# A gated cross-attention block: one set of norm factors for token tiles 8 to 15, and first score products split into high and low part

## The chip, the cores and the metric

The kernel runs on one core of one Trainium2 chip. The metric is the device time of one execution in microseconds (us). Three executions of the kernel before took 219.64, 219.65 and 219.75 us, the median is 219.65 us. Engines are named as in the profile: PE is TensorE, PEld its weight loads, DVE is VectorE, ACT is ScalarE, POOL is GpSimd, SP is SyncE.

## The reference

```python
x = x + jnp.tanh(g_xattn[0]) * xattn(ctx_1024, _layernorm(x, axis=-1))      # x: 2048 x 256, ctx: 1601 x 256
x = x + jnp.tanh(g_ffn[0]) * ffn(_layernorm(x, axis=-1), ...)
# xattn(enc, dec): a = softmax(enc @ dec.T over the 2048 tokens); return a.T @ enc
# ffn: one of 8 experts per token by argmax(xt @ gate_w + gate_b); (xt @ expert_w[e] + expert_b[e]) @ out_w + out_b
```

Only the head of the kernel matters here: the layer norm of x, its transpose y^T, and the scores, context rows by tokens. The norm is `(x - mean) / sqrt(var + 1e-5)` per token over 256 columns.

## The kernel before

The 2048 tokens are 16 tiles of 128 rows (NT = 16), the 1601 context rows are 13 tiles, 12 full ones and one of 65 rows. Every float32 operand of a large product is kept as two float16 tensors, a high half and a low half; a product is then three matmuls: high by high, high by low, low by high.

All engines run programs written out by hand; an engine takes its own instructions in the order of the code, and semaphores order engines against each other. The head of the program goes like this.

- SP and ACT issue the loads: x in five transfers (tiles 0 and 1, 2 and 3, then 4 to 7, 8 to 11, 12 to 15), the transposed context in three, then weights, context rows, and the four large transfers that fill `sorted_rows` in memory.
- DVE takes `bn_stats` and `bn_aggr` of each x tile. `scale(g)` turns four variances into factors: a reciprocal of ACT's square root (`root(g)`), a Newton step of four small instructions, and `nmr`, the negative mean times the factor. Between the small instructions stand the `bn_stats` of the next four tiles. There are four such sets (NX = 4 of XG = 4 tiles).
- `norm_tiles(g)` writes the normalised rows, two tiles on ACT and two on POOL, once `nmr_done` counts g + 1. POOL also splits the transposed context into high and low halves (`split_columns`).
- PE transposes two normalised tiles into one PSUM bank (`transposes(n)`, n = 0 to 7, bank 6 or 7 by turns). ACT copies the bank as the high half (`group_high`, `tr_hi_done`), DVE subtracts to get the low half (`group_low`, `tr_lo_done`).
- `first_scores(j, c)` makes the scores of context tile j (0 or 1) by chunk c of 512 tokens, which is the output of two groups n: six matmuls into bank 4j + c. DVE takes the maximum of each chunk of context tile 0 (`chunk_max`), then the maximum of the four (`smax`) and the bias (`nbias`); ACT takes the exponential of 2048 columns (line 537).
- PE then runs a loop over context tiles 2 to 11 (`scores`, 24 matmuls a tile). Tile j waits for the exponential of tile j - 2, as both use the same four banks.
- `keep_warm(n)` are transposes of the identity into a bank that nobody reads. They stand at the head (36) and behind the first two groups (20).

The order around the change is set by the code alone: no planner and no pool decides it.

Of the kernel before, what the change touches and what calls it, by code (L numbers as in the profile page):

```python
# [38 lines left out]
def bass_flamingo_gated_block(  # L39
# [33 lines left out]
    NX = NT // XG  # L73
    POOL_T = T - BANK
# [21 lines left out]
    with ExitStack() as stack:  # L96
# [123 lines left out]
        ps = stack.enter_context(nc.psum_tensor("ps", [P, 8, BANK], F32))  # L220
        C_BANKS, FOLD_BANKS, T_BANKS, G_BANK, R_BANK, BIAS_BANK = (7, 5), (2, 3, 4, 7), (6, 0), 1, 0, 4
# [51 lines left out]
        def group_io(n):  # L273

            src = ps[:, 6 + n % 2, :].rearrange("p (k c) -> p k c", k=KD)
            return src, [t[:, :, 2 * n * P:2 * (n + 1) * P] for t in (yT_hi, yT_lo)]
# [72 lines left out]
        def _(pool):  # L349
# [17 lines left out]
            def norm_tiles(g):  # L367

                pool.wait_ge(nmr_done, g + 1)
# [7 lines left out]
            split_columns(1, P)  # L377
            pool.wait_ge(ctxT_loaded[1], 16)
            for g in range(1, NX):
                norm_tiles(g)  # L380
                split_columns(g + 1, P)
            for j in range(NX + 1, 8):
                split_columns(j, P)
# [113 lines left out]
        def _(act):  # L497
# [4 lines left out]
            def root(g):  # L502
                act.wait_ge(stat2_done, XG * (g + 1))
                nc.scalar.activation(sd[:, XG * g:XG * (g + 1)], stat2[:, XG * g:XG * (g + 1), 1], ACT.Sqrt,
                                     bias=eps[:, 0:1]).then_inc(sd_ready, 1)

            def norm_tiles(g):

                act.wait_ge(nmr_done, g + 1)
# [129 lines left out]
        def _(dve):  # L639
            def aggregate(g):  # L640
                dve.wait_ge(stat6_done, XG * (g + 1))
                for i in range(XG * g, XG * (g + 1)):
                    nc.vector.bn_aggr(stat2[:, i, :], stat6[:, i, :]).then_inc(stat2_done, 1)

            def scale(g):

                w = slice(XG * g, XG * (g + 1))
                m = 5 * g

                def statistic(h):  # L650
                    if g + 1 < NX:
                        i = XG * (g + 1) + h
                        nc.vector.bn_stats(stat6[:, i, :], xt[:, i, :]).then_inc(stat6_done, 1)

                dve.wait_ge(sd_ready, g + 1)
                nc.vector.reciprocal(rs[:, w], sd[:, w]).then_inc(rs_done, 1)
                if g + 1 < NX:
                    dve.wait_ge(x_loaded[g + 1], 16)
                statistic(0)

                dve.wait_ge(rs_done, m + 1)
                nc.vector.tensor_tensor(newt[:, w], rs[:, w], rs[:, w], ALU.mult).then_inc(rs_done, 1)
                statistic(1)
                dve.wait_ge(rs_done, m + 2)
                nc.vector.scalar_tensor_tensor(out=newt[:, w], in0=stat2[:, w, 1], scalar=EPS, in1=newt[:, w],
                                               op0=ALU.add, op1=ALU.mult).then_inc(rs_done, 1)
                statistic(2)
                dve.wait_ge(rs_done, m + 3)
                nc.vector.tensor_scalar(newt[:, w], newt[:, w], -0.5, 1.5, ALU.mult, ALU.add).then_inc(rs_done, 1)
                statistic(3)  # L670
                dve.wait_ge(rs_done, m + 4)
                nc.vector.tensor_tensor(rs[:, w], rs[:, w], newt[:, w], ALU.mult).then_inc(rs_done, 1)
                if g + 1 < NX:
                    aggregate(g + 1)
                dve.wait_ge(rs_done, m + 5)
                nc.vector.scalar_tensor_tensor(out=nmr[:, w], in0=stat2[:, w, 0], scalar=-1.0, in1=rs[:, w],
                                               op0=ALU.mult, op1=ALU.mult).then_inc(nmr_done, 1)
# [5 lines left out]

            dve.wait_ge(x_first, 16)
            for i in range(XG):
                if i == 2:
                    dve.wait_ge(x_loaded[0], 16)
                nc.vector.bn_stats(stat6[:, i, :], xt[:, i, :]).then_inc(stat6_done, 1)
            aggregate(0)
            for g in range(NX):  # L690
                scale(g)
                if g:
                    group_low(2 * g - 2)
                    group_low(2 * g - 1)
# [5 lines left out]
            chunk_max(0)  # L700
            chunk_max(1)
            group_low(NG - 2)
            group_low(NG - 1)
# [314 lines left out]
        def _(pe):  # L1018
            def transposes(n):
                bank = ps[:, 6 + n % 2, :]  # L1020
# [12 lines left out]
                ins.then_inc(tr_ready, 1)  # L1033
# [19 lines left out]
            def first_scores(j, c):  # L1053

                pe.wait_ge(tr_hi_done, NG if j == 1 and c >= 2 else 2 * c + 2)
                pe.wait_ge(tr_lo_done, NG if j == 1 and c >= 2 else 2 * c + 2)
                pe.wait_ge(cT_ready, j + 1)
                ins = score_products(j, j, P, [c])
# [16 lines left out]
            keep_warm(20)  # L1075
            transposes(2)
            transposes(3)
            first_scores(0, 0)
            first_scores(1, 0)
            transposes(4)  # L1080
            transposes(5)
            first_scores(0, 1)
            first_scores(1, 1)
            transposes(6)
            transposes(7)
            first_scores(0, 2)
            first_scores(0, 3)
            first_scores(1, 2)
            first_scores(1, 3)
# [231 lines left out]
```

## Time and profile before

| what | value |
|---|---|
| median of three executions | 219.65 us |
| the profiled execution's own time | 219.72 us |
| its span | 218.0 us |
| busy: PE, DVE, POOL, ACT | 92%, 75%, 70%, 52% of the span |
| the chain that ended last: PE, DVE, POOL, issue | 57%, 14%, 8%, 6% |
| exponential of context tile 0 starts | 27.09 us |
| score loop on PE starts | 29.29 us |

The span lies within the execution; 1.7 us of the 219.72 us lie around it. The chain is followed back from the last instruction, and says which engine's work set the end at each time. It calls "issue" the time in which an engine waited for nothing that the profile links to a releaser. "Granted clock" is TensorE's clock as share of 2.4 GHz.

### The profile page before, as it was taken

The page shows a single profiled execution, that of the slowest core. Times are in us where ns is not written, and L with a number is a line of the kernel's source. Part 1 is how long each engine was busy: PE and PEld are TensorE (multiplying, and loading weights), DVE is VectorE, ACT ScalarE, POOL GpSimd, SP SyncE. Part 2 cuts the span into 40 slices and gives each one's busy share as a digit, 9 for nine tenths or more (in the row PEclk, how much of TensorE's full clock was granted, in tenths as well). Part 3 has the DMA queues.
Part 4 walks back from the last instruction along what each step waited for, and adds up shares of the span by engine and source line. Part 5 has one row for each costly group of instructions (what it writes and reads, how often), then busy time and mean ns, then how long its engine had stood idle before and what let it go on. Part 6 is the DMA issues. An engine that isn't in the chain of part 4 may idle for free.

```text
span 218.0 us, 5190 instructions
## 1 busy us (share of the span) xinstructions
PE 201.4 (92%) x1546; PEld 144.5 (66%) x1546; DVE 163.4 (75%) x523; ACT 113.0 (52%) x174; POOL 153.3 (70%) x200
## 2 busy tenths in 40 slices
PE   1999989999999999989999999999999999996980
PEld 1995434444443444778888979889999889685730
DVE  1699676989899998986887867677686895785860
ACT  2256595878778777855433334433344334653500
POOL 2357958989999866792969867888777820077773
PEclk9999999999999999999999999999999999999997
DMA  5999999991000050010024031331302313466321
GB/s 163 373 322 342 319 309 295 299 309 45 0 0 0 12 180 0 3 55 7 0 101 124 24 124 38 134 105 40 122 24 85 107 58 103 118 186 207 105 90 48
DMA packets 24700, 27.11 MB, mean 124 GB/s; under 512 B 2644, under 2 KB 23080, under 8 KB 24682
## 3 DMA queue, kind: packets, MB, share of 16 engines
q1 hardware_dynamic: 22730, 22.40, 34.7%
q0 software_dynamic: 1680, 4.22, 5.4%
q10 hardware_dynamic: 272, 0.26, 0.5%
q8 instruction: 10, 0.16, 0.3%
q14 instruction: 8, 0.07, 0.1%
HBM read 12.65 MB, written 13.76 MB: 121 GB/s over the span
## 4 chain that ended last, share of the span: by engine, by line
PE 57%; DVE 14%; POOL 8%; issue 6%; SPq 5%; DMA 4%; ACT 3%; POOLq 1%; DVEq 0%; ACTq 0%
PE ps L1044 21%; PE ps L1127 21%; PE ps L1068 4%; PE ps L1103 4%; SPq L344 3%; SPq L345 2%; DMA p_lo<-sorted_rows 2%; DVE smax L719 2%; PE ps L1262 2%; ACT prob L537 2%; DMA xr<-in_x_dram 2%; PE ps L1031 2%; POOL p_lo L397 2%; PE ps L1137 2%; POOL out_dram L493 1%
## 5 line engine op out<-in xcount | busy, mean ns | idle before, releaser
L1127 PE MATMUL ps<-cT_hi,p_hi 128*128 128x256 f16 x208 | 56.1, 272 | 0.8 <-DVE p_lo L761 0.8
L1127 PE MATMUL ps<-cT_hi,p_lo 128*128 128x256 f16 x194 | 52.8, 272 | 0.0
L1127 PE MATMUL ps<-cT_lo,p_hi 128*128 128x256 f16 x194 | 52.8, 272 | 0.0
L537 ACT ACTIVATE prob<-ps,nbias 128x2048 f32<-128x2048 f32 (+1 forms) x13 | 25.6, 1968 | 16.2 <-DVE nbias L722 12.7
L472 POOL TENSOR_SCALAR stage<-stage 128x512 f32<-128x512 f32 x16 | 23.9, 1495 | 13.9 <-ACT p_hi L557 7.9
L493 POOL DMA_INDIRECT out_dram<-p_lo x19 | 18.9, 993 | 19.9 <-DVE p_lo L962 14.7
L719 DVE TENSOR_REDUCE smax<-ps 128x2048 f32 (+2 forms) x12 | 27.5, 2291 | 5.2 <-PE ps L1044 5.1
L1044 PE MATMUL ps<-yT_hi,cT_hi 128*128 128x512 f16 (+1 forms) x104 | 28.7, 379 | 1.4 <-ACT prob L537 1.0
L1044 PE MATMUL ps<-yT_hi,cT_lo 128*128 128x512 f16 (+1 forms) x104 | 28.6, 379 | 0.0
L1044 PE MATMUL ps<-yT_lo,cT_hi 128*128 128x512 f16 (+1 forms) x104 | 28.6, 379 | 0.0
L540 ACT ACTIVATE p_hi<-prob 128x2048 f32 (+2 forms) x13 | 24.8, 1911 | 1.3
L1127 PEld LDWEIGHTS ps<-cT_hi,p_hi 128*128 128x128 f16 (+1 forms) x208 | 20.3, 98 | 3.7 <-DVE p_lo L761 1.1
L393 POOL CAST cT_hi<-ctxn 128x256 f16<-128x256 f32 (+1 forms) x12 | 16.0, 1332 | 9.1 <-DVE ctxn L731 9.1
L734 DVE TENSOR_TENSOR p_lo<-prob,p_hi 128x1536 f32 (+1 forms) x12 | 21.0, 1754 | 0.0
L1127 PEld LDWEIGHTS ps<-cT_hi,p_lo 128*128 128x128 f16 (+1 forms) x194 | 18.9, 98 | 2.3
L1127 PEld LDWEIGHTS ps<-cT_lo,p_hi 128*128 128x128 f16 (+1 forms) x194 | 18.9, 98 | 2.0
L1044 PEld LDWEIGHTS ps<-yT_hi,cT_hi 128*128 (+2 forms) x104 | 9.6, 99 | 15.2 <-issue 5.6
L575 ACT ACTIVATE bsd<-bstat,eps 128x1 f32<-128x1 f32 x16 | 4.7, 295 | 28.3 <-DVE bstat L839 28.3
L480 POOL DMA_INDIRECT sorted_rows<-xr,place x16 | 16.5, 1032 | 2.9 <-issue 2.9
L1044 PEld LDWEIGHTS ps<-yT_hi,cT_lo 128*128 (+2 forms) x104 | 10.3, 99 | 12.2
L1044 PEld LDWEIGHTS ps<-yT_lo,cT_hi 128*128 (+2 forms) x104 | 10.3, 99 | 11.7
L1262 PE MATMUL ps<-yT_hi,ctx 128*128 (+1 forms) x76 | 17.7, 295 | 0.0
(180 smaller groups left out, 458.1 us busy)
## 6 DMA issues: line engine op xcount, KB each, us to landing
sorted_rows<-empty SPq DMA_DIRECT2D x4, 2201.5 KB, 21.7
stage<-in_L_ffn_expert_w_t_dram SPq DMA_DIRECT2D x8, 512.0 KB, 4.1
p_lo<-sorted_rows SPq DMA_DIRECT2D x19, 129.5 KB, 2.1
xr<-in_x_dram SPq DMA_DIRECT2D x3, 512.0 KB, 6.4
ctx<-in_ctx_dram SPq DMA_DIRECT2D x1, 1536.0 KB
stage<-in_ctx_t_dram SPq DMA_DIRECT2D x1, 768.0 KB, 8.8
stage<-in_ctx_t_dram SPq DMA_DIRECT2D x1, 577.0 KB, 9.7
xr<-in_x_dram SPq DMA_DIRECT2D x2, 256.0 KB, 4.1
```

The costliest lines, as they stand in the source:

```text
L393: nc.gpsimd.tensor_copy(hi, ctxn[0:r, :]).then_inc(ctxn_hi_done, 1)
L472: nc.gpsimd.tensor_scalar(unit, unit, W_SCALE, None, ALU.mult).then_inc(wT_scaled, 1)
L480: nc.gpsimd.indirect_dma_start(sorted_rows, bass.IndirectOffsetOnAxis(ap=place[:, i:i + 1], axis=0), xr[:, i, :], None).then_inc(sorted_ou ...
L493: nc.gpsimd.indirect_dma_start(out_rows, bass.IndirectOffsetOnAxis(ap=srt_id[:, s, R_ID:R_ID + 1], axis=0), srt[:, s, 0:D], None, bounds_c ...
L537: nc.scalar.activation(prob[0:r, b, :], ps[0:r, 4 * b:4 * b + 4, :].rearrange("p a c -> p (a c)"), ACT.Exp, bias=nbias[0:r, bass.ds(j, 1)] ...
L540: nc.scalar.activation(p_hi[0:r, bass.ds(j, 1), :].rearrange("p a t -> p (a t)"), prob[0:r, b, :], ACT.Copy).then_inc(p_hi_ready, 1)
L719: nc.vector.tensor_reduce(smax[0:r, c], ps[0:r, 4 * b:4 * b + 4, :].rearrange("p a c -> p (a c)"), AX_X, ALU.max).then_inc(smax_done, 1)
L734: nc.vector.tensor_tensor(p_lo[0:r, c, 0:POOL_T].rearrange("p a t -> p (a t)"), prob[0:r, b, 0:POOL_T], p_hi[0:r, c, 0:POOL_T].rearrange(" ...
L1044: ins = nc.tensor.matmul(ps[0:r, 4 * b + c, :], w, other[:, k, c * BANK:(c + 1) * BANK], start=first, stop=last)
L1068: nc.tensor.transpose(ps[:, 5, c * P:(c + 1) * P], ident[:, :], ident[:, :])
L1127: ins = nc.tensor.matmul(ps[:, C_BANKS[b], 0:D], left[0:right.shape[0], j, bass.ds(i * P, P)], right, start=j == 0 and m == 0, stop=j == N ...
L1262: ins = nc.tensor.matmul(ps[:, O_BANKS[n % 2], 0:w], y2T[:, n % 4, part, k, :], other[:, k, columns], start=False, stop=m == 3 * KD - 1)
```

## The change

- The factors of tiles 8 to 11 and 12 to 15 are made in one set (`SETS` has three entries). The Newton step has three instructions instead of four, and `nmr` comes ahead of the next set's `bn_aggr`.
- ACT takes `root(1)` ahead of `norm_tiles(0)`, and the last two `norm_tiles` in a row. POOL takes its `norm_tiles` and context splits in another order.
- The 20 idle transposes are taken out.
- Groups 2 to 5 and so on use PSUM banks by `Y_BANKS`: 6, 7, 2, 3, 2, 3, 6, 7. A transposes call no longer waits for the high half, and the first four wait for no bank.
- `first_scores` is two functions: `first_high` (four matmuls on the high half of y^T) and `first_low` (two matmuls on the low half), and these are placed among the transposes.

```diff
+        Y_BANKS = (6, 7, 2, 3, 2, 3, 6, 7)
...
             root(0)
+            root(1)
             norm_tiles(0)
-            root(1)
-            for g in range(NX):
-                group_high(2 * g)
-                group_high(2 * g + 1)
-                if g + 2 < NX:
-                    root(g + 2)
-                if g + 1 < NX:
-                    norm_tiles(g + 1)
+            group_high(0)
+            group_high(1)
+            norm_tiles(1)
+            root(2)
+            group_high(2)
+            group_high(3)
+            norm_tiles(2)
+            norm_tiles(3)
+            for n in range(4, NG):
+                group_high(n)
...
+            scale(1, lambda n: statistic(2 * XG + n))
+            dve.wait_ge(x_loaded[3], 16)
+            for i in range(3 * XG, NT):
+                statistic(i)
+            aggregate(2)
+            group_low(0)
+            scale(2, lambda n: group_low(1) if n == 0 else None)
+            group_low(2)
+            group_low(3)
             def chunk_max(c):
...
-                if n >= 2:
-                    pe.wait_ge(tr_hi_done, n - 1)
-                    pe.wait_ge(tr_lo_done, n - 1)
+                if n >= 4:
+                    pe.wait_ge(tr_lo_done, n - 1 if n < 6 else n - 5)
...
+            def first_high(j, c):
+
+                pe.wait_ge(tr_hi_done, 2 * c + 2)
                 pe.wait_ge(cT_ready, j + 1)
-                ins = score_products(j, j, P, [c])
+                for k in range(KD):
+                    for part in (cT_hi, cT_lo):
+                        nc.tensor.matmul(ps[:, 4 * j + c, :], part[:, j, k * P:(k + 1) * P], yT_hi[:, k, c * BANK:(c + 1) * BANK],
+                                         start=k == 0 and part is cT_hi, stop=False)
+
+            def first_low(j, c):
+
+                pe.wait_ge(tr_lo_done, 2 * c + 2)
+                for k in range(KD):
+                    ins = nc.tensor.matmul(ps[:, 4 * j + c, :], cT_hi[:, j, k * P:(k + 1) * P], yT_lo[:, k, c * BANK:(c + 1) * BANK],
+                                           start=False, stop=k == KD - 1)
```

PE, from the first transposes of y on. In the rows, `ps<-ident,prob` are transposes of normalised tiles, `ps<-ident` the idle ones, `yT_hi` and `yT_lo` the halves of y^T. Before:

```order
L1031 MATMUL ps<-ident,prob 128x128 [waits y_pool]
L1031 MATMUL ps<-ident,prob 128x128 x3
L1066 UNCONDITIONAL_BRANCH
L1068 MATMUL ps<-ident 128x128 x4
L1066 REGISTER_ALU
L1066 COMPARE_AND_BRANCH
L1031 MATMUL ps<-ident,prob 128x128 [waits y_act,tr_lo_done,tr_hi_done]
L1031 MATMUL ps<-ident,prob 128x128 x3
L1031 MATMUL ps<-ident,prob 128x128 [waits y_pool,tr_lo_done,tr_hi_done]
L1031 MATMUL ps<-ident,prob 128x128 x3
L1044 MATMUL ps<-yT_hi,cT_hi 128x512 [waits cT_ready,tr_lo_done,tr_hi_done]
```

And the same place after:

```order
L1039 MATMUL ps<-ident,prob 128x128 [waits y_pool]
L1039 MATMUL ps<-ident,prob 128x128 x3
L1067 MATMUL ps<-yT_hi,cT_hi 128x512 [waits cT_ready,tr_hi_done]
L1067 MATMUL ps<-yT_hi,cT_lo 128x512
L1067 MATMUL ps<-yT_hi,cT_hi 128x512
L1067 MATMUL ps<-yT_hi,cT_lo 128x512
L1039 MATMUL ps<-ident,prob 128x128 [waits y_act]
L1039 MATMUL ps<-ident,prob 128x128 x3
L1039 MATMUL ps<-ident,prob 128x128 [waits y_pool]
L1039 MATMUL ps<-ident,prob 128x128 x3
L1067 MATMUL ps<-yT_hi,cT_hi 128x512 [waits cT_ready,tr_hi_done]
```

The idle transposes are gone; four products on the high half stand in their place, and the next transposes wait for neither half.

DVE, from the factors of tiles 8 to 11 to those of tiles 12 to 15. Before (the last set; the one ahead of it has `bn_stats` between its instructions):

```order
L682 TENSOR_TENSOR yT_lo<-ps,yT_hi 128x2x256 [waits tr_hi_done] x2
L656 RECIPROCAL rs<-sd 128x4 [waits sd_ready]
L662 TENSOR_TENSOR newt<-rs 128x4 [waits rs_done]
L665 SCALAR_TENSOR_TENSOR newt<-stat,newt 128x4 [waits rs_done]
L669 TENSOR_SCALAR newt<-newt 128x4 [waits rs_done]
L672 TENSOR_TENSOR rs<-rs,newt 128x4 [waits rs_done]
L676 SCALAR_TENSOR_TENSOR nmr<-stat,rs 128x4 [waits rs_done]
L682 TENSOR_TENSOR yT_lo<-ps,yT_hi 128x2x256 [waits tr_hi_done] x2
L698 TENSOR_REDUCE cmax<-ps 128x1 [waits chunk_ready] x2
```

And the joint set after:

```order
L654 BN_AGGR stat<-stat 128x2 x7
L659 TENSOR_TENSOR yT_lo<-ps,yT_hi 128x2x256 [waits tr_hi_done]
L666 RECIPROCAL rs<-sd 128x8 [waits sd_ready]
L659 TENSOR_TENSOR yT_lo<-ps,yT_hi 128x2x256 [waits tr_hi_done]
L669 SCALAR_TENSOR_TENSOR newt<-stat,rs 128x8 [waits rs_done]
L673 SCALAR_TENSOR_TENSOR newt<-newt,rs 128x8 [waits rs_done]
L677 SCALAR_TENSOR_TENSOR rs<-newt,rs 128x8 [waits rs_done]
L681 SCALAR_TENSOR_TENSOR nmr<-stat,rs 128x8 [waits rs_done]
L659 TENSOR_TENSOR yT_lo<-ps,yT_hi 128x2x256 [waits tr_hi_done] x2
L707 TENSOR_REDUCE cmax<-ps 128x1 [waits chunk_ready]
L659 TENSOR_TENSOR yT_lo<-ps,yT_hi 128x2x256 [waits tr_hi_done] x4
```

All eight late tiles get their factors here, ahead of the low halves of groups 2 and 3; the last four low halves now stand ahead of three of the four chunk maxima.

ACT, from its first high halves on. Before:

```order
L517 ACTIVATE yT_hi<-ps 128x2x256 [waits tr_ready] x2
L504 ACTIVATE sd<-stat,eps 128x4 [waits stat2_done]
L511 ACTIVATE prob<-xr,nmr,rs 128x256 [waits nmr_done]
L511 ACTIVATE prob<-xr,nmr,rs 128x256
L517 ACTIVATE yT_hi<-ps 128x2x256 [waits tr_ready] x2
L504 ACTIVATE sd<-stat,eps 128x4 [waits stat2_done]
```

After:

```order
L521 ACTIVATE yT_hi<-ps 128x2x256 [waits tr_ready] x2
L515 ACTIVATE prob<-xr,nmr,rs 128x256 [waits nmr_done]
L515 ACTIVATE prob<-xr,nmr,rs 128x256
L509 ACTIVATE sd<-stat,eps 128x8 [waits stat2_done]
L521 ACTIVATE yT_hi<-ps 128x2x256 [waits tr_ready] x2
```

The root that stood between the first high halves and the second pair of normalised tiles now stands behind them.

## Rows read from the trace of the kernel before

**Rows 1.** Chain of waits to 31 us: start, length (us), what.
```profile
4.89 7.04 PE ps L1068 x36
...
12.81 2.18 PE ps L1068 x20
14.99 0.87 PE ps L1031 x8
15.86 2.59 PE ps L1044 x12
...
25.99 0.70 DVE cmax L698
...
27.09 2.07 ACT prob L537 x2
```

**Rows 2.** Timeline of PE: start, length (us), instruction [idle before <-releaser].
```profile
18.35 1.06 PE L1031 MATMUL ps<-ident,prob 128*128 128x128 f32 x8
...
24.50 0.38 PE L1044 MATMUL ps<-yT_hi,cT_hi 128*128 128x512 f16 x1 [0.33 <-issue]
...
25.57 0.38 PE L1044 MATMUL ps<-yT_hi,cT_lo 128*128 128x512 f16 x1
...
28.16 0.38 PE L1044 MATMUL ps<-yT_hi,cT_lo 128*128 128x512 f16 x1
29.29 1.03 PE L1044 MATMUL ps<-yT_hi,cT_hi 128*128 128x512 f16 x4 [0.75 <-ACT prob L537]
```

**Rows 3.** Timeline of ACT.
```profile
12.41 1.08 ACT L517 ACTIVATE yT_hi<-ps 128x512 f16<-128x512 f32 x2 [1.66 <-PE ps L1031]
...
13.57 1.09 ACT L511 ACTIVATE prob<-xr,nmr,rs 128x256 f32<-128x256 f32 x2
...
16.93 0.30 ACT L504 ACTIVATE sd<-stat,eps 128x4 f32<-128x4 f32 x1 [0.38 <-DVE stat L643]
17.13 1.07 ACT L511 ACTIVATE prob<-xr,nmr,rs 128x256 f32<-128x256 f32 x2
```

**Rows 4.** Timeline of DVE.
```profile
4.69 0.75 DVE L688 BATCH_NORM_STATS2 stat<-xr 128x6 f32<-128x256 f32 x2 [4.69 <-DMA xr<-in_x_dram]
...
7.29 0.18 DVE L656 RECIPROCAL rs<-sd 128x4 f32<-128x4 f32 x1 [0.36 <-ACT sd L504]
...
9.30 0.13 DVE L676 SCALAR_TENSOR_TENSOR nmr<-stat,rs 128x4 f32<-128x4 f32 x1
...
11.19 0.57 DVE L662 TENSOR_TENSOR newt<-rs 128x4 f32<-128x4 f32 x1
...
12.93 0.38 DVE L643 BATCH_NORM_AGGREGATE stat<-stat 128x2 f32<-128x6 f32 x4
...
19.49 0.16 DVE L676 SCALAR_TENSOR_TENSOR nmr<-stat,rs 128x4 f32<-128x4 f32 x1
...
20.85 1.28 DVE L698 TENSOR_REDUCE cmax<-ps 128x1 f32<-128x512 f32 x2
23.11 1.29 DVE L682 TENSOR_TENSOR yT_lo<-ps,yT_hi 128x512 f16<-128x512 f32 x2 [0.98 <-ACT yT_hi L517]
```

**Rows 5.** Timeline of POOL.
```profile
11.07 0.67 POOL L365 TENSOR_TENSOR cT_lo<-stage,cT_hi 128x256 f16<-128x256 f32 x1
...
19.76 1.09 POOL L371 TENSOR_SCALAR prob<-xr,rs,nmr 128x256 f32<-128x256 f32 x2 [0.52 <-DVE nmr L676]
...
31.70 1.86 POOL L393 CAST cT_hi<-ctxn 128x256 f16<-128x256 f32 x1 [2.26 <-DVE ctxn L731]
...
48.71 1.86 POOL L393 CAST cT_hi<-ctxn 128x256 f16<-128x256 f32 x1 [0.98 <-DVE ctxn L731]
```

**Rows 6.** Line 293, the last three loads of x.
```profile
L293 SPq DMA_DIRECT2D xr<-in_x_dram x3: 469/507/525, 1.8 to 2.9; - x3
...
DMA to landing us min/median/max: 5.4/6.4/7.4
```

**Rows 7.** Groups by line, PE, from 5.8 to 6.8 us: count | busy us, mean ns.
```profile
L1068 PE MATMUL ps<-ident 128*128 128x128 f32 x6 | 1.5, 421 | 0.0
```

**Rows 8.** The same view from 11.8 to 12.8 us.
```profile
L1068 PE MATMUL ps<-ident 128*128 128x128 f32 x4 | 0.8, 272 | 0.0
```

**Rows 9.** Chain of waits over the whole span.
```profile
29.29 10.53 PE ps L1044 x48
...
45.33 2.30 DVE smax L719
...
64.21 2.07 ACT prob L537 x2
```

More of the change, by code:

```diff
@@ L377, in _ @@
             split_columns(1, P)
+            norm_tiles(1)
             pool.wait_ge(ctxT_loaded[1], 16)
[L379 to L382, printed above, removed]
+            split_columns(2, P)
+            split_columns(3, P)
+            norm_tiles(2)
+            norm_tiles(3)
+            for j in range(4, 8):
                 split_columns(j, P)
@@ L639, in _, with statistic @@
         def _(dve):
+            def statistic(i):
+                nc.vector.bn_stats(stat6[:, i, :], xt[:, i, :]).then_inc(stat6_done, 1)
             def aggregate(g):
-                dve.wait_ge(stat6_done, XG * (g + 1))
-                for i in range(XG * g, XG * (g + 1)):
+                a, b = SETS[g]
+                dve.wait_ge(stat6_done, b)
+                for i in range(a, b):
                     nc.vector.bn_aggr(stat2[:, i, :], stat6[:, i, :]).then_inc(stat2_done, 1)
[L645 to L677, printed above, removed]
             def group_low(n):
@@ L682, in group_low, with scale @@
                 nc.vector.tensor_tensor(lo, src, hi, ALU.subtract).then_inc(tr_lo_done, 1)
-            dve.wait_ge(x_first, 16)
[L685 to L688, printed above, removed]
-            aggregate(0)
[L690 to L694, printed above, removed]
+            def scale(g, between):
+                w = slice(*SETS[g])
+                m = 4 * g
+                dve.wait_ge(sd_ready, g + 1)
+                nc.vector.reciprocal(rs[:, w], sd[:, w]).then_inc(rs_done, 1)
+                between(0)
+                dve.wait_ge(rs_done, m + 1)
+                nc.vector.scalar_tensor_tensor(out=newt[:, w], in0=stat2[:, w, 1], scalar=EPS, in1=rs[:, w],
+                                               op0=ALU.add, op1=ALU.mult).then_inc(rs_done, 1)
+                between(1)
+                dve.wait_ge(rs_done, m + 2)
+                nc.vector.scalar_tensor_tensor(out=newt[:, w], in0=newt[:, w], scalar=-0.5, in1=rs[:, w],
+                                               op0=ALU.mult, op1=ALU.mult).then_inc(rs_done, 1)
+                between(2)
+                dve.wait_ge(rs_done, m + 3)
+                nc.vector.scalar_tensor_tensor(out=rs[:, w], in0=newt[:, w], scalar=1.5, in1=rs[:, w],
+                                               op0=ALU.add, op1=ALU.mult).then_inc(rs_done, 1)
+                between(3)
+                dve.wait_ge(rs_done, m + 4)
+                nc.vector.scalar_tensor_tensor(out=nmr[:, w], in0=stat2[:, w, 0], scalar=-1.0, in1=rs[:, w],
+                                               op0=ALU.mult, op1=ALU.mult).then_inc(nmr_done, 1)
@@ new lines, in _ @@
+            dve.wait_ge(x_first, 16)
+            statistic(0)
+            statistic(1)
+            dve.wait_ge(x_loaded[0], 16)
+            statistic(2)
+            statistic(3)
+            aggregate(0)
+            dve.wait_ge(x_loaded[1], 16)
+            scale(0, lambda n: statistic(XG + n))
+            aggregate(1)
+            dve.wait_ge(x_loaded[2], 16)
+            scale(1, lambda n: statistic(2 * XG + n))
+            dve.wait_ge(x_loaded[3], 16)
+            for i in range(3 * XG, NT):
+                statistic(i)
@@ L700, in _ @@
             chunk_max(0)
+            for n in range(4, NG):
+                group_low(n)
             chunk_max(1)
-            group_low(NG - 2)
-            group_low(NG - 1)
             chunk_max(2)
@@ L1019, in transposes @@
             def transposes(n):
[L1020 to L1023 removed]
+                bank = ps[:, Y_BANKS[n], :]
+                if n >= 4:
+                    pe.wait_ge(tr_lo_done, n - 1 if n < 6 else n - 5)
                 g = n // 2
```

46 lines of the change are left out of this document (28 added, 18 removed).

## The prediction

> **What bounds the kernel now.** I read the page's chain of waits first, then the chain of the first 31 us, then the timelines of single engines there. The whole chain is mostly PE. In the head it is PE alone: 36 idle transposes, the transposes of y, 20 more idle ones, then products [rows 1]. It leaves PE once, at 25.99 us, for the last chunk maximum on DVE, the two small steps behind it and the exponential of context tile 0, which starts at 27.09 us [rows 1]. PE has issued its last product of context tile 1 by then (28.16 us) and waits 0.75 us for the exponential, which reads the banks it writes next; the score loop starts at 29.29 us [rows 2]. From there on the chain is products, row maximum and exponential of the same tile, round and round [rows 9]. So what counts is how early the exponential of tile 0 starts.
>
> PE's two stalls in the head are printed as "issue" or not at all, but the code names them. The transposes of groups 4 and 5 start at 18.35 us, just after ACT's two normalised tiles end (17.13 + 1.07 = 18.20) [rows 2, 3]. The products of 24.50 us come right after DVE's last low halves end (23.11 + 1.29 = 24.40) [rows 2, 4], since `first_scores` waits for all low halves. And the 20 idle transposes hold PE from 12.81 to 14.99 us [rows 1].
>
> **Factors, roots and normalised tiles.** Before, the first `nmr` starts at 9.30 us, behind an aggregate [rows 4]. Reciprocal plus four steps at 0.40 us each now puts it at 7.29 + 1.6 = 8.9 us [rows 4]. ACT however takes `root(1)` ahead, which needs the second aggregate (9.0 to 9.4), so its tiles 0 and 1 start at 9.7 us and end at 10.8. PE is in its 36 idle transposes until 11.93 us [rows 1], so neither shift counts; ACT's first high halves start at 12.41 and end at 13.49 us as before [rows 3].
>
> Second set: reciprocal at 9.75, four steps, `nmr` at 11.35 us. The steps now have two SBUF inputs each. One such instruction of before, at 11.19 us, took 0.57 us and ended at 11.76, when POOL's subtraction of 11.07 + 0.67 = 11.74 ended [rows 4, 5]; two such delays bring `nmr` to 12.2 us at worst. ACT takes it at 13.5 us only, behind its high halves, so this is free. The loads of x land 5.4 to 7.4 us after their issue at 1.8 to 2.9 us [rows 6], thus by 10.3 us, ahead of need.
>
> Joint set: four `bn_stats` at 0.34 each (two take 0.75 us [rows 4]) end by 13.5 us, eight aggregates at 0.08 (four take 0.38 [rows 4]) by 14.2, low half of group 0 by 14.9 at 0.65 each [rows 4]. ACT's root comes behind its tiles, at 14.6, and costs 0.30 us [rows 3]; reciprocal 14.9, low half of group 1 to 15.7, four steps at 0.2 us, `nmr` by 16.5 us. ACT and POOL then need 1.09 us for two tiles each [rows 3, 5]: tiles 8 to 11 by 17.6, tiles 12 to 15 by 18.7 us. Before, the last `nmr` was at 19.49 and POOL's last tiles began at 19.76 us [rows 4, 5]. The set is late for its first half and two to three microseconds early for its second.
>
> **PE.** Taking out the 20 idle transposes frees 2.18 us, but the next transposes need ACT's tiles 4 and 5: 13.49 + 1.09 = 14.6 us, so they start 0.2 us earlier than before, no more. What fills the gap is real work: four products on the high half from 13.5 to 14.4 us. From 14.65 us PE has 44 products left instead of 48, at 2.59 / 12 = 0.216 us [rows 1], and three times 0.87 us of transposes [rows 1]: 9.50 + 2.61 = 12.1 us, end at 26.76 us if no wait opens. Before, the same point is 28.16 + 0.22 = 28.38 us [rows 2].
>
> Waits that could open, in order: high half of group 3 (PE comes at 16.35, ready 16.2, slack 0.15); tiles 8 to 11 (PE 18.95, ready 17.6); tiles 12 to 15 (20.7, ready 18.7); low half of group 5 ahead of chunk 2, which takes over the bank (21.6, ready 21.35, slack 0.25); low half of group 7 (23.75, ready 23.1). DVE's low halves of groups 2 and 3 end at 17.8 us, first needed at 18.95 us. None opens, two are thin.
>
> **The tail to the exponential.** The last product of chunk 3 is issued 12 products before PE's end, by 26.76 - 2.59 = 24.17 us; before, the maximum came 0.20 us after that point (25.57 + 0.22 to 25.99 [rows 1, 2]), now 24.4 us. DVE has its last low half done at 23.1 and then two queued maxima (1.28 us for two [rows 4]), free at 24.3 us. Both are level. The steps to the exponential take 27.09 - 25.99 = 1.10 us [rows 1]: it starts at 25.5 us, 1.59 us earlier. PE ends 0.7 to 0.9 us ahead of the exponential's end, as before. For the added waits on PE, which no row prices (0 to 0.3 us in all, the latter being the one wait of 0.33 us in [rows 2]), I take 0.04 us: PE issued 12 products in a row without a seam.
>
> **Carried to the end.** POOL's total work in the head is the same; it ends about 2 us earlier and needed only to be ready for 31.70 us, where it had been idle for 2.26 us; at 48.71 us it was idle 0.98 us for DVE again [rows 5]. So the loop has no clock of its own against which the gain would be lost. SP issues nothing new; its waits are for work of the loop. The context rows must land 1.55 us earlier than was tested by 31 us; they are issued ahead of the padding transfers, and I put nothing on it. Everything behind the exponential moves by the same amount.
>
> Sum: 1.59 - 0.04 = 1.55 us. From the profiled execution's 219.72 us (span 218.0) that is 218.17 us, span 216.45; the median lies 0.07 us below the profiled one, so 218.1 us.
>
> **Rivals.**
>
> *The thin waits open.* If high half 3, low half 5 and the DVE queue each come 0.2 to 0.3 us late, the exponential starts 0.6 to 0.7 us later: gain 0.9 us, 218.75 us. For it: DVE and PE are level at 24.3 and 24.4 us. Against: three errors of one sign. Chance 0.14.
>
> *The gain does not travel.* The loop's long POOL passage ends in the exponential at 64.21 us, released by POOL [rows 9]. Would POOL, or the load of the context rows, be tied to absolute time, less than 0.4 us would be left: 219.4 us. Against it stand POOL's idle times [rows 5]. Chance 0.07.
>
> *More comes out.* If the loop's first turns, which now start with POOL 0.5 us further ahead, lose a stall as well, or the head gains 0.4 us more: 217.65 us. Chance 0.07.
>
> *The clock falls: slower.* The idle transposes were PE's cover between 12.81 and 14.99 us. Now PE idles 0.7 us there and again 0.25 us, right after its first real work. At the head the transposes last 421 ns [rows 7], later 272 ns [rows 8]: TensorE began at 1.2 GHz, after idling, and was at 2.4 GHz by 11.8 us, though the page's clock column shows full speed throughout. A stretch at 1.2 GHz as long as that first one has a price: 36 transposes took 7.04 us, at the later pace (20 in 2.18 us) they take 3.92 [rows 1], so 3.1 us lost on an engine that now sets every step. Less the 1.55 gained it is 221.2 us. It decides if the clock falls at all in 13.5 to 26 us. Against it: after the 0.75 us pause ahead of 29.29 us four matmuls still take 1.03 us [rows 2]. The Trainium skill speaks for it in "TensorE: Matmul & The Clock Gate", section "A second HAM failure mode: psum-queue depth-cycling": small idle times between groups of matmuls, as a kernel goes round its PSUM banks, can make the clock swing. By that rule this form would be slower, by the 29.29 us row it would not; no row shows a pause so soon after the warm-up. Chance 0.06.
>
> **How the numbers follow.** Forecast 0.66, alone 217.9 to 218.5 us. A measurement of this kernel tells 0.2% (0.44 us) from no change, so faster means under 219.21 us: forecast, more, and nearly all of the thin waits, 0.85. Same: the rest of the thin waits and the lost gain, 0.08. Slower: the clock and what is not thought of, 0.07. The range leaves out the clock, the lost gain and the extreme of each side: 217.6 to 219.2 us.
>
> **What would show it.** The exponential of tile 0 starts at 25.5 us and the loop at 27.7 us; PE has pauses of about 0.7 us near 13 us and none over 0.1 us from 14.7 to 26.8 us; the joint `nmr` at 16.4 us; the last chunk maximum at 24.4 us. Products issued 0.43 us apart in the head would be the clock. An exponential at 26.1 us would be the thin waits. An exponential at 25.5 us and a span over 217 us would mean that the gain is lost in the loop.

## The result, and the profile after

The changed kernel takes 217.43 us (median of 4 executions, 217.24 to 217.81), the kernel before beside it 219.69 us. The ratio is 0.9896, 95% interval 0.9883 to 0.9908: 1.0% faster. The forecast was 218.1 us, 1.55 us gained, with a range of 217.6 to 219.2 us. The measured gain is 2.26 us, and 217.43 us lies below the range. The profiled execution took 217.24 us, its span is 215.5 us.

The chain of waits of the changed kernel to 31 us (start, length in us, what) answers to [rows 1]. L1085 is the idle transposes, L1039 the transposes of y, L1067 and L1074 the products on its high and low half.

```profile
1.31 4.40 DMA xr<-in_x_dram
...
5.74 0.77 DVE stat L648 x2
...
9.48 0.30 ACT sd L509
9.78 0.99 ACT prob L515 x2
...
10.82 0.67 PE ps L1039 x4
...
11.51 1.09 ACT yT_hi L521 x2
...
12.65 1.04 PE ps L1067 x4
13.69 1.02 PE ps L1039 x8
...
22.46 1.82 DVE cmax L707 x3
...
24.69 2.07 ACT prob L544 x2
```

The idle transposes are no longer in it. The head now begins with the second load of x and runs through DVE's statistics, ACT's second root and ACT's first tiles into PE. The exponential of tile 0 starts at 24.69 us, 2.40 us before the 27.09 us of [rows 1]. Where the difference comes from is in the timeline of PE (with idle time and releaser):

```profile
4.79 5.66 PE L1085 MATMUL ps<-ident 128*128 128x128 f32 x36 [4.79 <-DMA xr<-in_x_dram]
10.82 1.09 PE L1039 MATMUL ps<-ident,prob 128*128 128x128 f32 x8 [0.37 <-ACT prob L515]
12.65 0.39 PE L1067 MATMUL ps<-yT_hi,cT_hi 128*128 128x512 f16 x1 [0.74 <-ACT yT_hi L521]
...
13.62 1.09 PE L1039 MATMUL ps<-ident,prob 128*128 128x128 f32 x8
...
26.89 1.03 PE L1052 MATMUL ps<-yT_hi,cT_hi 128*128 128x512 f16 x4 [0.75 <-ACT prob L544]
```

The same 36 idle transposes took 5.66 us here and 7.04 us in [rows 1]. PE's groups from 9 to 10 us show why (count, then busy us and mean ns of one), the kernel before first, then the changed one:

```profile
L1068 PE MATMUL ps<-ident 128*128 128x128 f32 x6 | 1.5, 421 | 0.0
...
L1085 PE MATMUL ps<-ident 128*128 128x128 f32 x12 | 1.5, 273 | 0.0
```

The changed kernel's profile is at the fast pace there, that of the kernel before is still at the slow one. PE was then free at 10.45 us and waited for ACT's tiles to 10.82 us. Everything behind stands 0.8 to 1.0 us earlier than I had it (first products 12.65 for 13.5, next transposes 13.62 for 14.65). PE has its last product issued at 26.0 us (25.54 us plus two at 0.216) for 26.8.

### The profile page after: what moved, and what is told of

The parts are those of the page before. It is cut to its first block, busy times and chain, and to the rows that moved or that the text cites. A ratio compares the mean times of both kernels' runs of the same rounds, so it can differ in the third digit from the quotient of the medians.

```text
span 215.5 us, 5128 instructions
## 1 busy us (share of the span) xinstructions
PE 198.8 (92%) x1526; PEld 140.6 (65%) x1526; DVE 161.9 (75%) x514; ACT 113.0 (52%) x173; POOL 153.1 (71%) x200
## 3 DMA queue, kind: packets, MB, share of 16 engines
HBM read 12.65 MB, written 13.76 MB: 123 GB/s over the span
## 4 chain that ended last, share of the span: by engine, by line
PE 64%; DVE 15%; POOL 7%; ACT 5%; issue 4%; DMA 2%; POOLq 1%; DVEq 0%; SPq 0%; ACTq 0%
PE ps L1153 21%; PE ps L1052 17%; PE ps L1129 10%; PE ps L1288 6%; DVE smax L728 2%; DMA xr<-in_x_dram 2%; PE ps L1266 2%; ACT prob L544 2%; PE ps L1067 2%; POOL p_lo L401 2%; PE ps L1163 2%; PE ps L1279 2%; PE ps L1039 1%; POOL cT_hi L397 1%; POOL ow_lo L441 1%
## 5 line engine op out<-in xcount | busy, mean ns | idle before, releaser
L544 ACT ACTIVATE prob<-ps,nbias 128x2048 f32<-128x2048 f32 (+1 forms) x13 | 25.6, 1967 | 15.7 <-DVE nbias L731 12.8
L1052 PE MATMUL ps<-yT_hi,cT_hi 128*128 128x512 f16 (+1 forms) x88 | 22.7, 380 | 1.0 <-ACT prob L544 1.0
L1052 PE MATMUL ps<-yT_hi,cT_lo 128*128 128x512 f16 (+1 forms) x88 | 22.6, 379 | 0.0
L1052 PE MATMUL ps<-yT_lo,cT_hi 128*128 128x512 f16 (+1 forms) x88 | 22.6, 379 | 0.0
L484 POOL DMA_INDIRECT sorted_rows<-xr,place x16 | 16.5, 1032 | 3.0 <-issue 3.0
L587 ACT ACTIVATE ctx<-xr 128x256 f32 (+1 forms) x16 | 9.6, 600 | 13.3 <-DVE xr L855 13.3
L1052 PEld LDWEIGHTS ps<-yT_hi,cT_hi 128*128 (+1 forms) x88 | 8.1, 99 | 13.0 <-issue 4.9
L1052 PEld LDWEIGHTS ps<-yT_hi,cT_lo 128*128 (+1 forms) x88 | 8.7, 99 | 10.3
```

The costliest lines, as they stand in the source:

```text
L484: nc.gpsimd.indirect_dma_start(sorted_rows, bass.IndirectOffsetOnAxis(ap=place[:, i:i + 1], axis=0), xr[:, i, :], None).then_inc(sorted_ou ...
L544: nc.scalar.activation(prob[0:r, b, :], ps[0:r, 4 * b:4 * b + 4, :].rearrange("p a c -> p (a c)"), ACT.Exp, bias=nbias[0:r, bass.ds(j, 1)] ...
L1052: ins = nc.tensor.matmul(ps[0:r, 4 * b + c, :], w, other[:, k, c * BANK:(c + 1) * BANK], start=first, stop=last)
```

## The experiments

Since time differs between executions of one kernel, this table has for each profiled execution its own time, the start of the exponential of tile 0 in it, and the difference of the two; the medians are of all executions of the kernel.

| kernel | median us (executions) | profiled us | exponential at | difference |
|---|---|---|---|---|
| before | 219.65 (3) | 219.72 | 27.09 | 192.6 |
| before, again | 219.61 (1) | 219.61 | 27.13 | 192.5 |
| changed | 217.43 (4) | 217.24 | 24.69 | 192.6 |
| changed, again | 217.50 (4) | 217.52 | 24.93 | 192.6 |
| changed, 24 idle at the head | 217.38 (4) | 217.38 | 24.89 | 192.5 |
| changed, 48 idle at the head | 218.65 (12) | 217.70 | 25.15 | 192.6 |
| factors, roots and copies alone | 220.01 (10) | 220.88 | 28.29 | 192.6 |
| PE's order alone | 219.37 (10) | 219.24 | 26.75 | 192.5 |
| before, no middle idle ones | 221.81 (4) | 220.34 | 27.38 | 193.0 |
| the same, again | 223.99 (1) | 223.99 | 28.65 | 195.3 |
| changed, idle ones back | 218.64 (10) | 218.38 | 25.71 | 192.7 |
| changed, root back | 217.77 (4) | 218.43 | 25.10 | 193.3 |
| changed, 24 idle at the head, context load moved, first try | 217.49 (6) | 217.57 | 24.94 | 192.6 |
| changed, 24 idle at the head, context load behind x | 220.88 (11) | 219.48 | 26.98 | 192.5 |
| context tile 1 later | 217.25 (4) | 217.21 | 24.66 | 192.6 |
| the same, 32 idle at the head | 217.22 (5) | 217.40 | 24.66 | 192.7 |

In 13 of 16 rows the difference is 192.5 to 192.7 us, whatever the head did, over a range of 3.6 us. So the step "everything behind the exponential moves by the same amount" is shown. Where it is larger, something happened behind the head as well, which I come back to.

### The changed kernel again, and other numbers of idle transposes at its head

```diff
-            keep_warm(36)
+            keep_warm(24)      # second kernel; 48 in the third
```

> The changed kernel once more. In its first profile the 36 idle transposes ended at 10.45 us, in that of the kernel before at 11.93 us, since they came down from 421 to 272 ns at about 8.2 us instead of 10.9 us. Theory A (the moment at which TensorE's clock rises differs by chance from execution to execution, and only the changed kernel passes it on): the time scatters between 217.2 and 218.2 us, in step with where the fast transposes begin. Theory B (the rise is early because of the change): fast transposes begin at 8.2 us again and the time stays at 217.2 to 217.4 us.

> The changed kernel with 24 idle transposes at the head in place of 36. PE would then come to the first transposes of y at 10.0 us even if every idle one is at the slow pace, ahead of ACT's tiles at 10.78 us. Theory A: the same as the best runs of the changed kernel, 217.2 us, with less scatter, as long as the clock rises by 11 us. Rival (fewer idle transposes leave a pause that keeps the clock down): PE's first transposes of y and first products run at the slow pace, and the time is 218 us or more.

> The changed kernel with 48 idle transposes. If their end sets the start of everything behind it, twelve more at 0.109 us cost 1.31 us less the 0.37 us for which PE waited for ACT: +0.9 us with an early clock rise, +1.3 us with a late one: 218.2 to 218.9 us. If the head were not bound there, 217.4 us as without them.

> The kernel before once more, for where its fast transposes begin. Theory A: anywhere between 8 and 11.5 us, with the time at 219.7 us all the same, since the factors of tiles 4 to 7 (13.35 us) and the 20 idle transposes hold its next step. Theory B: at 10.9 us again. If an early rise here brings the time down, the difference between the two kernels is smaller than measured.

The kernel before, profiled again, answers the first question: the idle transposes ended early here too, and it did not gain from it.

```profile
4.84 5.90 PE L1068 MATMUL ps<-ident 128*128 128x128 f32 x36 [4.84 <-DMA xr<-in_x_dram]
10.66 1.09 PE L1031 MATMUL ps<-ident,prob 128*128 128x128 f32 x8
...
14.80 1.07 PE L1031 MATMUL ps<-ident,prob 128*128 128x128 f32 x8 [0.87 <-ACT prob L511]
```

PE started the first transposes at 10.66 us in place of 11.77, ended its 20 middle idle ones early, and then waited 0.87 us for ACT's tiles 4 and 5, whose factors were not made before 13.4 us. The next transposes start at 14.80 us as in the first profile, and the time is 219.61 us. Theory A in its first half holds: the moment at which the idle transposes come down from 421 to 273 ns, TensorE's rise from 1.2 to 2.4 GHz, differs between executions of one and the same kernel (7.04 and 5.90 us for the kernel before). Over eleven profiles with 36 idle transposes these took from 5.44 to 7.05 us. Theory B is not ruled out altogether: with PE's old order they took 5.90 to 7.05 us (five profiles), with the new one 5.44 to 6.58 us (six). The ranges overlap, and too few executions were profiled to say if the change shifts the moment. Of A's second half only part holds: the changed kernel's eight executions lie within 0.6 us, since an earlier or later end of the idle transposes costs nothing as long as it comes ahead of ACT's tiles. Its second profile shows what else moves it: the second load of x landed at 5.98 us in place of 5.74, PE's start moved from 10.82 to 11.06 and the time from 217.24 to 217.52 us.

PE's first transposes of y with 24 and with 48 idle ones ahead:

```profile
11.02 1.09 PE L1039 MATMUL ps<-ident,prob 128*128 128x128 f32 x8 [1.80 <-ACT prob L515]
...
11.45 1.04 PE L1039 MATMUL ps<-ident,prob 128*128 128x128 f32 x8
```

With 24 PE waited 1.80 us for ACT and nothing was lost (217.38 us). With 48 the idle ones do set the start: 11.45 us in the profile, the exponential 0.46 us later, and the time scatters from 217.70 to 220.96 us over 12 executions. I had expected 218.2 to 218.9 us; the median is in it, the scatter is more than four times what I had allowed. The moment of the rise does not account for all of it: an end as late as in [rows 1] and twelve more at 0.109 us would start PE at some 13.1 us, which makes about 219.3 us, an estimate. The three slowest (220.29, 220.51 and 220.96 us) have mean granted clocks of 0.982 to 0.989, the other nine 0.992 to 0.995; none of the three was profiled, so the cause is open.

### The two parts of the change by themselves

The first kernel has DVE, ACT and POOL of the changed kernel and PE of the kernel before; the second the reverse.

```diff
-        Y_BANKS = (6, 7, 2, 3, 2, 3, 6, 7)
+        Y_BANKS = (6, 7, 6, 7, 6, 7, 6, 7)
         # first kernel: transposes, first_scores and the PE program as before
         # second kernel: only transposes, first_high, first_low, their order and Y_BANKS as changed
```

> DVE, ACT and POOL as in the changed kernel, PE and its banks as before (20 idle transposes in the head's middle, products in one piece, transposes waiting for both halves). Theory A (the two parts pay only together): the low halves of groups 0 and 1 now come behind the aggregates, at 14.8 and 15.5 us, so PE's transposes of groups 2 and 3 start later than before (14.8 us), and PE still has all 48 products behind them: 219.4 to 219.7 us. Theory B (early factors carry the gain): about 218 us.

> PE and its banks as in the changed kernel, DVE, ACT and POOL as before. Theory A: tiles 12 to 15 are normalised behind the high halves of groups 4 and 5, which PE now delivers later; ACT ends them at about 21.8 us where PE wants them at 20.8 us, so about 0.6 us are gained: 219.1 us. Theory B (the PE order is the whole gain): 217.8 us or less.

The factors alone: 220.01 us, 0.3 us slower than before, and 0.3 us over what I expected. The joint set puts the low halves of groups 0 and 1 behind eight aggregates, and the old PE order waits for them ahead of the next transposes, shown by this timeline of DVE, with PE's transposes of groups 2 and 3 last:

```profile
8.30 0.18 DVE L666 RECIPROCAL rs<-sd 128x4 f32<-128x4 f32 x1 [1.43 <-DMA xr<-in_x_dram]
...
14.53 0.64 DVE L654 BATCH_NORM_AGGREGATE stat<-stat 128x2 f32<-128x6 f32 x8
15.08 0.66 DVE L659 TENSOR_TENSOR yT_lo<-ps,yT_hi 128x512 f16<-128x512 f32 x1
...
15.77 0.64 DVE L659 TENSOR_TENSOR yT_lo<-ps,yT_hi 128x512 f16<-128x512 f32 x1
...
15.85 1.29 PE L1040 MATMUL ps<-ident,prob 128*128 128x128 f32 x8 [0.79 <-issue]
```

The first of those low halves ends at 15.74 us, and PE's transposes start at 15.85 us. This execution took 220.88 us, 0.9 us over the median: the third load of x came late, DVE stood idle 1.43 us for it, and its first reciprocal came at 8.30 us for 7.35 in the changed kernel. So the profile shows the wait, and the medians its price.

PE's order alone: 219.37 us, by the medians 0.35 us gained where I expected 0.6. Eight executions took 219.24 to 219.56 us and two took 220.88 and 221.30 us, so that the ratio is 1.0001 with an interval of 0.9981 to 1.0020: a gain is not shown clear of the noise. PE of this kernel, then its ACT:

```profile
14.68 1.09 PE L1031 MATMUL ps<-ident,prob 128*128 128x128 f32 x8 [1.09 <-ACT prob L512]
...
21.95 1.07 PE L1031 MATMUL ps<-ident,prob 128*128 128x128 f32 x8 [0.94 <-ACT prob L512]
```

```profile
19.76 1.08 ACT L518 ACTIVATE yT_hi<-ps 128x512 f16<-128x512 f32 x2 [1.54 <-PE ps L1031]
20.73 1.08 ACT L512 ACTIVATE prob<-xr,nmr,rs 128x256 f32<-128x256 f32 x2
```

The last tiles stand behind the high halves of groups 4 and 5 on ACT and end at 21.8 us, as computed; PE waits 0.94 us for them. It also waits 1.09 us for tiles 4 and 5. So the parts give, by the medians, -0.3 and +0.35 us alone and 2.26 us together: with either part left in its old form, PE meets a wait in these profiles that the whole change does not have.

### Without the middle idle transposes

```diff
             transposes(1)
-            keep_warm(20)
             transposes(2)
```

> The kernel before without its 20 idle transposes in the middle. With the clock up early PE already waited 0.87 us behind them for ACT's tiles 4 and 5; so nothing is gained: 219.6 to 219.7 us. The pause of PE is then 2 us or more. The rival of the clock expects the transposes and products behind it at the slow pace (products 0.43 us apart) and 221 us.

> The kernel before without its 20 middle idle transposes, once more, for a profile of an execution with a low clock: three of four executions took 221.6 to 222.5 us with a mean granted clock of 0.983 to 0.989, one 220.34 us with 0.993. If the pause of 2.2 us makes the clock fall, the products of the head are 0.43 us apart for some time behind it and the time is about 222 us; if the first clock rise is only late, the idle transposes at the head end after 12 us, the products are 0.22 us apart and the time is at most 220.4 us.

I expected no difference; the kernel is 1.0% slower (ratio 1.0105, interval 1.0087 to 1.0122). Its second profile, of an execution of 223.99 us, shows where the head loses time. PE's timeline; then the stretches, whose last three columns are granted clock, DMA share and GB/s; then PE's groups from 17 to 18 us and from 22 to 23 us:

```profile
14.76 1.06 PE L1031 MATMUL ps<-ident,prob 128*128 128x128 f32 x8 [2.93 <-ACT prob L511]
```

```profile
10.00:15.00 5.00, 2.07 (x19) 1.86 (x18) 4.22 (x20) 3.11 (x8) 3.08 (x7) 1.00 0.81 274
15.00:20.00 5.00, 5.00 (x21) 2.32 (x20) 4.47 (x20) 2.37 (x5) 3.02 (x6) 0.66 1.02 309
20.00:25.00 5.00, 5.00 (x33) 3.25 (x32) 2.82 (x5) 3.02 (x6) 4.67 (x10) 1.00 1.09 336
```

```profile
L1044 PE MATMUL ps<-yT_hi,cT_lo 128*128 128x512 f16 x2 | 1.3, 631 | 0.0
...
L1044 PE MATMUL ps<-yT_lo,cT_hi 128*128 128x512 f16 x3 | 1.1, 379 | 0.0
```

After a pause of 2.93 us the granted clock is 0.66 on average over 15 to 20 us: part of it at 1.2 GHz, with matmuls of 631 ns in place of 379. The transposes right behind the pause still ran at the fast pace (1.06 us), the slow products follow them. The exponential comes at 28.65 us, 1.5 us behind the same kernel with its idle transposes. The first profile of this kernel, of 220.34 us and with a clock of 0.993, had a pause of 2.23 us and no fall in the head. The other three executions took 221.56 to 222.51 us with clocks of 0.983 to 0.989; that they lost their time in the same way is likely and not shown.

The rule weighed in the prediction (the Trainium skill, "TensorE: Matmul & The Clock Gate", section "A second HAM failure mode: psum-queue depth-cycling") is of small idle times that come often between groups of matmuls. These traces do not bear it out for the changed kernel: its pause is 0.74 us, and the granted clock of its two profiles is 1.00 from 10 to 25 us. What fell here fell behind one long pause.

### The idle transposes back in the changed kernel

```diff
-            first_high(0, 0)
+            keep_warm(20)
             transposes(2)
             transposes(3)
+            first_high(0, 0)
             first_high(1, 0)
```

> The changed kernel with the 20 idle transposes put back behind groups 0 and 1 and the first four products placed behind the transposes of groups 2 and 3. By my sum the four products moved are worth 0.86 us, and the idle ones end at 14.0 us where PE now starts the next transposes at 13.6 us, 0.4 us: 218.6 to 218.8 us. If PE did not set the head, 217.4 us.

218.64 us, as expected: 1.1 to 1.2 us over the changed kernel. PE's transposes of groups 2 and 3, then of groups 4 and 5:

```profile
14.01 1.04 PE L1039 MATMUL ps<-ident,prob 128*128 128x128 f32 x8
...
19.20 1.04 PE L1039 MATMUL ps<-ident,prob 128*128 128x128 f32 x8
```

In the changed kernel these start at 13.62 and 18.17 us. So the first come 0.39 us later, and the stretch between them is 0.64 us longer. That is less than the 0.86 us of four products, since the changed kernel has small waits in this stretch, 0.2 us in all, that are gone here. Together it is 1.03 us, and the exponential comes 1.02 us later.

### The root on ACT

```diff
             root(0)
-            root(1)
             norm_tiles(0)
+            root(1)
```

> The changed kernel with ACT's second root behind its tiles 0 and 1 again. In the changed kernel's profile this root (9.48 us) stands in the chain, between the second aggregate and the tiles that PE waits for. If it costs 0.4 us there, PE starts its first transposes at 10.5 us, when the idle ones end, in place of 10.8 to 11.1 us. But the second root is then 0.7 us later, the factors of tiles 4 to 7 at 12.7 to 12.9 us in place of 12.2, and ACT could take them at 12.2: so the second transposes are 0.2 to 0.4 us later. Theory: 217.5 to 217.8 us, the root ahead is worth its place although it delays the first tiles. If my prediction's step were right (neither shift counts), 217.45 us and the same start of PE.

217.77 us, in the expected range and by the medians 0.3 us slower than the changed kernel; the intervals of the two ratios overlap (0.9895 to 0.9925 against 0.9883 to 0.9908), so that it is slower is likely and not shown. ACT and DVE of this kernel:

```profile
9.14 1.09 ACT L515 ACTIVATE prob<-xr,nmr,rs 128x256 f32<-128x256 f32 x2 [1.89 <-DVE nmr L681]
10.14 0.28 ACT L509 ACTIVATE sd<-stat,eps 128x4 f32<-128x4 f32 x1
...
12.89 1.08 ACT L515 ACTIVATE prob<-xr,nmr,rs 128x256 f32<-128x256 f32 x2
```

```profile
12.49 0.14 DVE L681 SCALAR_TENSOR_TENSOR nmr<-stat,rs 128x4 f32<-128x4 f32 x1
```

The first tiles are ready 0.5 us earlier (9.14 for 9.69), the factors of tiles 4 to 7 0.4 us later (12.49 for 12.08). In this profile the idle transposes ran late and PE started at 11.28 us; with 48 idle ones a start at 11.45 us went with an exponential at 25.15 us, here it is 25.10. The later factors cost nothing in this execution, as ACT was free for tiles 4 and 5 only at 12.89 us. So the comparison rests on the medians, and the profile does not show where the root's place would cost time. This execution also lost 0.8 us behind the head.

### The load of the context columns

```diff
-            act.dma_start(ctxT[:, :, 0:CT_CUTS[1]], ...)
             act.wait_ge(eps_ready, 1)
             nc.scalar.activation(spare[:, 0:1], eps[:, 0:1], ACT.Sqrt)
+            act.dma_start(ctxT[:, :, 0:CT_CUTS[1]], ...)      # first try
             # second try: act.wait_ge(x_first, 16) and the load stand first; POOL splits it behind norm_tiles(0)
...
-            keep_warm(36)
+            keep_warm(24)      # in both tries
```

Both tries have 24 idle transposes at the head, so they are compared with that kernel's 217.38 us.

> The changed kernel with 24 idle transposes at the head, and with ACT's load of the first context columns (256 KB) issued behind its first square root, at 2.7 us in place of 0.8 us. The changed kernel's chain begins with the second load of x, landing at 5.7 to 6.0 us, and the same head goes 217.24, 217.38 and 217.52 us with its tiles on ACT at 9.69, 9.9 and 9.93 us. If the load of x is the bound, the second load lands up to 0.6 us earlier and the time is 216.8 to 217.1 us. If something else sets the start, 217.4 us.

> The changed kernel with 24 idle transposes at the head, ACT's load of the first context columns issued only when the first load of x has landed, and POOL's split of it behind the first normalised tiles. In the run before of this kind the load was in fact issued at 0.93 us, so that run tested nothing of it. If the 256 KB hold up the second load of x (5.7 to 6.0 us), it lands at about 5.2 us, ACT's tiles start 0.5 us earlier, and the time is 216.9 us. If they don't, 217.4 us.

The first try tested nothing of the load: it was issued at 0.93 us, ahead of the square root that stands before it in the program and ran at 2.09 us. The second did move it: the first load of x landed at 3.9 us (before 4.7), the second at 5.57 us (5.74 to 5.99 in the other forms of the changed kernel), a gain of 0.2 to 0.4 us in the cause. But PE's 24 idle transposes, which start with the first load, then ended at 8.24 us, and PE stood idle for 2.40 us. Its first transposes of y, and the stretch from 10 to 15 us:

```profile
10.64 1.97 PE L1040 MATMUL ps<-ident,prob 128*128 128x128 f32 x8 [2.40 <-ACT prob L516]
...
10.00:15.00 5.00, 3.46 (x12) 2.23 (x13) 4.55 (x23) 2.95 (x7) 2.76 (x7) 0.53 0.93 301
```

The granted clock is 0.53 on average there, so nearly all of the stretch is at 1.2 GHz. The first transposes of y took 1.97 us in place of 1.09, PE waited another 0.90 us for POOL's later split, and the kernel takes 220.88 us, scattered from 219.48 to 222.31 us over 11 executions, of which the profiled one is the fastest. What the earlier load gave was lost to these two; what it would give with PE kept busy was not tried.

### Products of the second context tile later

```diff
-            first_high(1, 1)
             transposes(4)
             transposes(5)
             first_low(0, 1)
-            first_low(1, 1)
             transposes(6)
             transposes(7)
+            first_high(1, 1)
...
             pe.wait_ge(tr_lo_done, NG)
+            first_low(1, 1)
             first_high(1, 2)
```

> The changed kernel with the products of context tile 1, chunk 1, placed later: the four high ones behind the last transposes, the two low ones behind all chunks of context tile 0. Theory (PE sets the head from 14.55 us on, and only what stands ahead of chunk 3 of tile 0 counts for the exponential): two products fewer ahead of it, and the transposes of groups 4 and 5 start when their tiles are ready at 17.4 us: the exponential of tile 0 at 24.3 to 24.4 us in place of 24.7 to 24.9, PE's pause ahead of the loop shorter by the same, 0.3 to 0.4 us gained: 217.1 us. Rival (DVE's queue of low halves and maxima sets it): 217.45 us.

> The later placing of context tile 1's products with 32 idle transposes at the head. Its one profile had the clock up late, so that the idle ones ended at 11.07 us, 0.3 us behind ACT's tiles, and still its median was 217.25 us. With four fewer they end by 10.6 us in that case: 216.9 to 217.2 us. If the late clock was not in its other executions, 217.25 us again.

217.25 us and 217.22 us: ahead of the changed kernel's 217.43 and 217.50 us by 0.2 to 0.3 us, less than I expected, and the intervals of the ratios overlap (0.9877 to 0.9905 against 0.9883 to 0.9908), so that it is faster than the changed kernel is likely and not shown. PE:

```profile
26.85 1.03 PE L1052 MATMUL ps<-yT_hi,cT_hi 128*128 128x512 f16 x4 [0.32 <-ACT prob L544]
```

PE's pause ahead of the loop is 0.32 us in place of 0.75. The exponential starts at 24.66 us though PE had its first transposes at 11.07 us, 0.25 us later than in the changed kernel's profile. With 32 idle ones the start is ACT's tiles again, at 11.03 us, and nothing more comes out. What is left to take by the order of products is at most that 0.32 us, by this profile.

## Why the prediction was wrong

- **Which wait sets the time: right.** The exponential of tile 0 rules, and a constant 192.6 us lies behind it.
- **First transposes "until 11.93 us, so neither shift counts": wrong, and this is the miss.** I took the end of the 36 idle transposes from one profile as fixed. It lies between 10.2 and 11.9 us in eleven profiles. The profile I read had the late end; in both profiles of the changed kernel it was an earlier one, and then ACT's tiles (10.77 us) set PE's start, at 10.82 us. That is 0.95 to 1.1 us earlier than the step had it, and the exponential came 0.81 us earlier than the 25.5 us forecast. An estimate from the kernel with 48 idle ones says what the late end would have made of it: there PE started at 11.45 us and the exponential at 25.15 us, so a start at the 11.77 us of the kernel before puts it at 25.5 us, and with 192.6 us behind it the time at 218.1 us, the forecast. All eight executions of the changed kernel took less, 217.24 to 217.81 us. The Trainium skill says it in "TensorE: Matmul & The Clock Gate", section "Part 1: The HAM clock gate": the number of slow matmuls at the start of one and the same kernel differs from run to run. By that, a time that hangs on idle transposes needs a range of its own; the traces here agree, with 5.44 to 7.05 us for the same 36. Whether the early end is chance alone or in part brought by the change stays open; the step fails by either.
- **Root ahead of the tiles: wrong in kind.** It is no free shift; it stands in the chain at 9.48 us. I had ACT's tiles ending at 10.8 us because of it, as they did; what failed is that this does not count. With it taken back the median is 0.3 us higher all the same.
- **Why the kernel before does not gain from an early rise: not asked.** Its next step hangs on factors made at 13.35 us. In the changed kernel this `nmr` started at 12.08 us and ended at 12.22, inside the 11.35 to 12.2 us that I had computed and called free. It is not free: with the factors at 13.35 us ACT could not have begun its tiles 4 and 5 at 12.48 us, and an early start of PE would have stopped there.
- **PE's work from there: right.** From 13.62 us with 44 products and 24 transposes, my 12.1 us put the end at 25.7; the last product is issued by 26.0 us. Two small waits opened, 0.09 us ahead of the transposes of 13.62 us and 0.15 us ahead of the products of 15.57 us; the second is the high half of group 3, whose slack I had at 0.15.
- **Joint set at 16.5 us: right by 0.3.** It ended at 16.22 us, and no wait of PE for tiles 8 to 15 is left.
- **Tail 1.10 us, PE and DVE level: right in size.** DVE's last maximum ended the chain (22.46 to 24.28 us, three in a row).
- **Gain carried through the loop: right.** POOL's idle time ahead of its first context tile is still 2.2 us, as in [rows 5]. POOL of the changed kernel:

```profile
29.29 1.86 POOL L397 CAST cT_hi<-ctxn 128x256 f16<-128x256 f32 x1 [2.22 <-DVE ctxn L740]
```

- **The rivals.** The thin waits and the lost gain did not come. More came out, 0.67 us over the forecast where the rival had 0.45 us. The rival let the head gain more without saying by what, so that it came near is luck. The clock did not fall in the changed kernel's profiles; its price I had from the slow stretch at the start, 3.1 us, while the fall profiled without the middle idle transposes cost 1.5 us in the head.
- **The 20 middle idle transposes "hold PE from 12.81 to 14.99 us": true of that profile only.** They cost next to nothing there, as ACT's tiles would have held PE to 14.7 us. Taken out alone they cost 2.1 us by the medians, so they were cover. With the four products in their place the granted clock stayed at 1.00, and the products are work that had to be done anyway.

## What to carry to other kernels

Filler whose length depends on when the clock rises has a different length in each execution: profile it more than once, and compute the next step both ways before calling anything hidden behind it. Two edits that each remove one of two waits on the same step have to be judged together: alone these gave -0.3 and, not clear of noise, +0.35 us, together 2.26. Filler on TensorE was better replaced by real work here than just taken out.

## What the runs showed that I had not expected

- The same 36 transposes at the program's start took 5.44 to 7.05 us; the median of the kernel before moved by only 0.1 us between the sets of executions (219.65 to 219.76 us) all the same.
- A pause of 1.80 us behind 24 idle transposes did no harm in four executions (217.31 to 217.59 us). The first try with the context load has the same head and a pause of 1.73 us; four of its six executions took 217.32 to 217.57 us, the others 218.04 and 218.85 us, unprofiled.
- A pause of 2.93 us and one of 2.40 us had TensorE at 1.2 GHz for part of the next microseconds, one of 2.23 us did not.
- The profiled execution of 223.99 us lost 1.5 us in the head and another 2.7 us behind the exponential, where its granted clock was 0.83 from 200 to 210 us. That fall, too, stands behind a pause: PE waits 2.6 us for DVE to 203.1 us, behind a load of `sorted_rows`. The 218.43 us execution lost 0.8 us behind the head with full clock, and its PE has a pause of 2.2 us at the same place. But that wait is 1.8 us in the kernel before and not there in the changed kernel's first profile, and both have 192.6 us behind the exponential; so what the loss comes from stays open.
